# A dense graph matrix built window by window: where the chunk limits are loaded, how the keys are shifted, and how a sum is opened

### What is the reference?

```
src, dst = src[_o], dst[_o]            # 41250 edges, sorted by dst
deg = segment_sum(ew, col) + 1.0       # col = dst, row = src
norm = dinv[row] * ew * dinv[col]
agg = segment_sum(norm[:, None] * x[row], col)
```

### Which lines change?

Three things change in `dense_graph`. First, each engine keeps the limits of the coming window in two registers of its own (`bounds`): they are loaded for window 0 ahead of the loop, and `each_window` loads those of window w + 1 behind its inner loop (`set_bounds`). The table has one entry more, for the load behind the last window. Second, DVE's shift of the key table waits for the second-half key one-hot (`hot_key`) and no longer for all of the turn's one-hots, and nothing waits behind the shift; instead, the next turn's first key one-hot waits for it, by a count kept in the register `shifts`. Third, PE's opening matmul covers 2 columns, with `start=True`, and the closing one goes: the opening matmul of the next window signals that a window is done, and one matmul into bank 7 does so for the last.

```
-        lim_i = sb("lim_i", [1, NWIN], I32)
+        lim_i = sb("lim_i", [1, NWIN + 1], I32)
...
-        def each_window(eng, w, begun, work):
-
-            first, end = limits(eng, w)
-            with eng.Fori(first, end, GR) as ch:
+        def bounds(eng, name):
+
+            pair = [eng.alloc_register(name + n) for n in ("_first", "_end")]
+            set_bounds(eng, pair, 0)
+            return pair
+
+        def set_bounds(eng, pair, w):
+
+            for r, value in zip(pair, limits(eng, w)):
+                eng.reg_mov(r, value)
+
+        def each_window(eng, w, pair, begun, work):
+
+            with eng.Fori(eng.snap(pair[0], min_val=0, max_val=NC_E - 1), eng.snap(pair[1], min_val=1, max_val=NC_E), GR) as ch:
                 work(ch, count(eng, begun))
                 eng.reg_add(begun, begun, 1)
+            set_bounds(eng, pair, w + 1)
...
-            nc.vector.scalar_tensor_tensor(lim_i[:], lim1[:, 1], float(PACK), lim1[:, 0], ALU.mult, ALU.add).then_inc(lims, 1)
+            nc.vector.memset(lim_i[:, NWIN:], PACK)
+            nc.vector.scalar_tensor_tensor(lim_i[:, 0:NWIN], lim1[:, 1], float(PACK), lim1[:, 0], ALU.mult, ALU.add).then_inc(lims, 1)
             dve.wait_ge(lims, 1)
             begun = counter(dve, "begun_dve")
+            pair = bounds(dve, "bounds_dve")
+            shifts = counter(dve, "shifts")
+            dve.sem_inc(moved, 1)
...
+                    if h == 0:
+                        dve.wait_ge(moved, dve.snap(shifts, min_val=0, max_val=NWIN) + 1)
                     nc.vector.tensor_tensor(pairs(G[:, h, :, :]), for_each_chunk(key_iota[:].rearrange("p a w -> p (a w)"), T * WIN // 2),
-                                            pair_for_all(key[:, h], T * WIN // 2), ALU.is_equal)
+                                            pair_for_all(key[:, h], T * WIN // 2), ALU.is_equal).then_inc(hot_key, 1)
...
             with dve.Fori(0, NWIN) as w:
-                each_window(dve, w, begun, one_hots)
-                dve.wait_ge(hot_dve, count(dve, begun) * 2 + 2)
+                each_window(dve, w, pair, begun, one_hots)
+                dve.wait_ge(hot_key, count(dve, begun) * 2)
                 nc.vector.tensor_scalar(key_iota[:], key_iota[:], float(WIN), None, ALU.add).then_inc(moved, 1)
-                dve.wait_ge(moved, w + 1)
+                dve.reg_add(shifts, shifts, 1)
...
                     pe.wait_ge(win_out, w + 1)
-                    nc.tensor.matmul(ps[:, 5 + half, :], zero_b[:, 0:128], zero_b[:], start=True, stop=True)
-                    each_window(pe, w, begun, windows(5 + half))
-                    nc.tensor.matmul(ps[:, 5 + half, 0:2], zero_b[:, 0:128], zero_b[:, 0:2], start=False, stop=True,
-                                     skip_group_check=True).then_inc(win_done, 1)
+                    nc.tensor.matmul(ps[:, 5 + half, 0:2], zero_b[:, 0:128], zero_b[:, 0:2], start=True, stop=True).then_inc(win_done, 1)
+                    each_window(pe, w, pair, begun, windows(5 + half))
+            nc.tensor.matmul(ps[:, 7, 0:2], zero_b[:, 0:128], zero_b[:, 0:2], start=True, stop=True).then_inc(win_done, 1)
...
             def copy_out(w, bank):
-                act.wait_ge(win_done, w + 1)
+                act.wait_ge(win_done, w + 2)
```

More of the change, by code:

```diff
@@ L259, in dense_graph @@
             sem("hot_one"), sem("hot_dve"), sem("hot_act"), sem("used"), sem("win_done"), sem("win_out"))
-        copied, copied_act, moved = sem("copied"), sem("copied_act"), sem("moved")
+        copied, copied_act, moved, hot_key = sem("copied"), sem("copied_act"), sem("moved"), sem("hot_key")
         block = c.enter_context(nc.Block(no_gpsimd_drain=True))
@@ L310, in _ @@
             begun = counter(pool, "begun_pool")
+            pair = bounds(pool, "bounds_pool")
             def fetch(ch, at):
@@ L321, in _ @@
             with pool.Fori(0, NWIN) as w:
-                each_window(pool, w, begun, fetch)
+                each_window(pool, w, pair, begun, fetch)
         @block.vector
@@ L448, in _ @@
             begun = counter(pe, "begun_pe")
+            pair = bounds(pe, "bounds_pe")
             def windows(bank):
@@ L491, in _ @@
             begun = counter(act, "begun_act")
+            pair = bounds(act, "bounds_act")
             def last_part(ch, at):
@@ L504, in last_parts @@
             def last_parts(w):
-                each_window(act, w, begun, last_part)
+                each_window(act, w, pair, begun, last_part)
             def copy_out(w, bank):
-                act.wait_ge(win_done, w + 1)
+                act.wait_ge(win_done, w + 2)
                 for i, dense in enumerate((MT, CT)):
```

### What did one profiled run look like?

How to read it: one execution, slowest core, us unless ns; L and a number is a source line. 1 busy time by engine, 2 the same in 40 slices (tenths; PEclk the granted TensorE clock), 3 DMA queues, 4 the chain that set the end, 5 groups by cost and what they waited for, 6 DMA issues and landing times. The chain is left out here.

```text
span 1811.0 us, 24872 instructions
## 1 busy us (share of the span) xinstructions
PE 1465.1 (81%) x8595; PEld 1141.0 (63%) x8596; DVE 1044.4 (58%) x1865; ACT 517.6 (29%) x1225; POOL 219.9 (12%) x328
## 2 busy tenths in 40 slices
PE   4777777899387737962888887999959899999997
PEld 2566666675184315532777774555537898988887
DVE  6677667446741136998999987431164453264254
ACT  2466665000211104101555552220021222132122
POOL 0122221030202000000000005000008201111200
PEclk9999999899757977985999998999979999999999
DMA  5000001002536962320122101100012100000011
GB/s 146 0 0 0 0 0 38 6 9 87 205 99 245 389 216 96 66 60 0 40 45 57 29 14 63 28 1 0 0 20 61 36 10 27 27 18 10 27 43 44
DMA packets 77519, 102.48 MB, mean 57 GB/s; under 512 B 33042, under 2 KB 57743, under 8 KB 76311
## 3 DMA queue, kind: packets, MB, share of 16 engines
q1 hardware_dynamic: 75386, 93.13, 17.3%
q0 software_dynamic: 1280, 6.29, 1.0%
q10 hardware_dynamic: 770, 1.92, 0.4%
HBM read 90.33 MB, written 11.01 MB: 56 GB/s over the span
## 5 line engine op out<-in xcount | busy, mean ns | idle before, releaser
L1380 PE MATMUL ps<-B,gat_room 125*125 125x97 f32 x1600 | 197.1, 280 | 84.3 <-DVE gat_room L1340 84.3
L1380 PEld LDWEIGHTS ps<-B,gat_room 125*125 125x125 f32 x1600 | 184.5, 192 | 97.3 <-DVE gat_room L1340 94.9
L460 PE MATMUL ps<-gat_room,g_A 125*128 125x250 bf16 x1600 | 181.5, 271 | 56.8 <-ACT g_A L501 56.8
L460 PEld LDWEIGHTS ps<-gat_room,g_A 125*128 125x128 bf16 x1600 | 152.3, 98 | 87.3 <-ACT g_A L501 71.8
L501 ACT ACTIVATE g_A<-g_A,g_act_edges 125x128 bf16<-125x128 bf16 x400 | 127.7, 390 | 87.2 <-DVE g_A L392 87.1
L1144 DVE CUSTOM_DVE_ANT_0 g_junk<-g_srow,MN 125x1250 bf16<-125x1250 f32 x90 | 138.2, 1536 | 5.2 <-DMA g_srow<-ald 2.4
L1335 ACT ACTIVATE gat_room<-gat_room,g_scol 125x1250 f32<-125x1250 f32 x80 | 106.9, 1338 | 104.5 <-DVE gat_room L1329 104.5
L1329 DVE SCALAR_TENSOR_TENSOR gat_room<-g_ab,g_scol 125x1250 f32<-125x1250 f32 x80 | 120.5, 1508 | 3.6 <-PE ps L1380 3.1
L1340 DVE SCALAR_TENSOR_TENSOR gat_room<-gat_room,CT 125x1250 f32<-125x1250 f32 x80 | 116.2, 1452 | 1.3 <-ACT gat_room L1335 1.3
L392 DVE TENSOR_TENSOR g_A<-g_lo_iota,g_mine 125x512 bf16<-125x512 int16 x100 | 42.1, 421 | 73.1 <-issue 68.3
L1722 POOL CAST a_wh<-a_raw 128x768 fp32r<-128x768 f32 x24 | 23.7, 986 | 485.4 <-PE ps L1752 250.7
(11 more groups left out here) (347 smaller groups left out, 2932.6 us busy)
## 6 DMA issues: line engine op xcount, KB each, us to landing
expert_w<-in_L_ffn_wo_dram SPq DMA_DIRECT2D x14, 1152.0 KB, 14.1
expert_w<-in_L_ffn_wi_dram SPq DMA_DIRECT2D x10, 1152.0 KB, 13.2
g_ab<-abd SPq DMA_DIRECT2D x9, 1093.8 KB
gat_room<-in_L_ffn_wi_dram SPq DMA_DIRECT2D x6, 1152.0 KB, 15.7
g_srow<-ald SPq DMA_DIRECT2D x9, 546.9 KB
c_fold_w<-in_L_gnn_W_dram SPq DMA_DIRECT2D x12, 384.0 KB, 4.4
gat_room<-in_L_gnn_W_dram SPq DMA_DIRECT2D x4, 1152.0 KB, 6.8
a_raw<-in_L_ffn_Wqk_dram SPq DMA_DIRECT2D x12, 384.0 KB, 3.5
```

Source lines behind the costliest of these rows:

```text
L460: last = nc.tensor.matmul(sums[:, off:off + T * WIN], A[:, h, i, g, :], G[:, h, g, :], start=False, stop=True, skip_group_check=True)
L1380: last = nc.tensor.matmul(ps[:NT, bank, at:at + C + 1], P[:, i % PR, t * NT:(t + 1) * NT], hx[:, s, h, :], start=(s == 0 and t % GO == 0), ...
```

### How fast was the old version?

| | us |
| --- | --- |
| median of 3 runs | 1803.55 |
| lowest and highest of them | 1792.58, 1804.47 |
| the profiled execution, its own time | 1812.21 |
| its span, first to last instruction | 1811.0 |
| the loop over the windows, within that span | 250.33 |

### What was predicted before the run?

DVE's serial instruction stream was taken to bound the loop. Cutting the turn from 4.97 to 4.05 us saves 48 x 0.92 = 44 us, so 1803.5 - 44 = 1759.5 us, range 1746 to 1776.

### Did it help?

Change in run time: -2.8%.

The changed kernel takes 1754.99 us (median of 4 runs, 1749.76 to 1763.51), the kernel before 1804.01 us (4 runs). The ratio is 0.972, with a 95% interval from 0.967 to 0.977. The prediction was 1759.5 us, in a range from 1746 to 1776, against a median of 1803.55. The profiled execution of the changed kernel has a span of 1756.2 us, 54.8 us less than before.

What follows compares the result with a forecast made beforehand.

Steps and rivals of the forecast that it cites:

- What bounds the loop: Loop in `dense_graph`: no engine is full; DVE's own serial instruction stream sets the 4.97 us turn, with 68.3 us "issue" idle.
- The load stretch beneath the vector work: DVE's 0.7 us of address, load and arithmetic moves under its vector work; cover just sufficient, key shift starts where it did.
- the load is slower there: Rival: DVE's load takes 568 ns beside a busy engine; turn 4.31 us, gain 32 us, 1772 us; chance 0.07.
- waits until DVE is empty: Rival: DVE's load starts only once the engine is empty; turn 5.03 us, 3 us more, 1806 us; chance 0.10.
- 1820 us: Rival: DVE's load waits for an empty engine and also costs 568 ns; turn 5.3 us, +16 us; chance 0.03.
- From the shift to the next one-hot: DVE's sequencer without a wait behind the key shift: 0.1 addition, 0.3 outer loop, 0.4 us up to the source one-hot.
- the 4.05 of the sum: Forecast turn of DVE's loop, 4.05 us (4.0 to 4.15), 0.92 us less than before.
- The floor of 3.9 us: Shortest turn, since DVE's second source one-hot needs all 32 previous matmuls; would be worth 51 us.
- A sequencer that passes a waiting instruction: Rival: DVE's sequencer doesn't stand at waits; turn 3.9 us, gain 51 us, 1752 us; chance 0.10.
- What would show it: Changed profile: source one-hot every 4.05 us, loop end near 263 us, DVE idle near 0.5 us a turn, still "issue".
- the signs I gave for being wrong: Load starting only after the products, shift clearly behind them, or source one-hot's idle time put down to PE or GpSimd.
- The whole time: Whole kernel: 44 us off the 1803.5 us median gives 1759.5 us; a profile like the earlier one gives 1768.

Runs made afterwards that it cites:

- e6: Changed kernel, but DVE loads the next window's limits twice in a row behind its inner loop: turn 4.82 us, 1797.25 us.
- e2: Kernel before with only the waits around the key shift changed, limits still loaded at each window's head: turn 4.05 us, 1762.26 us.
- e5: Changed kernel, but DVE loads the next limits between the second half's key one-hot and the wait for its source one-hot: turn 3.81 us, 1752.38 us.
- e7: The changed kernel run again with no edit: turn 3.97 us, 1760.63 us.
- e4: Changed kernel with PE's opening matmul over 512 columns again: turn 3.97 us, 1753.85 us.

### Why was the prediction right, point by point?

*What bounds the loop.* Right. The idle time before the source one-hots fell by 47.3 us and the loop by 47.5, with DVE, ACT and GpSimd as busy as before; e6 shows from the other side that a longer chain costs its own length in every turn.

*The load stretch beneath the vector work.* Right, and at least as tight as the prediction put it. It had 1.2 to 1.25 us from the loop's counter (154.8 on the clock of the earlier trace rows) to the shift (156.0 to 156.05); the changed kernel has 1.25 (153.11 to 154.36), and the shift follows the products by 0.03 us. In e2, where no load stands ahead of it, the shift starts 0.08 us before the record of the products ends (153.37 against 153.45), so the stretch reaches some 0.1 us beyond its cover. The load took 304 ns at the median over 51, as in the earlier trace rows, now beside a working engine. That the load is slower there, or waits until DVE is empty, were the rivals that ended at 1772, 1806 and 1820 us; this row and the load's start at 153.4 exclude them. (The 1806 has a slip: 157.0 + 0.8 - 152.72 is a turn of 5.08 and not 5.03, which would have made 1809.)

*From the shift to the next one-hot.* The term that was mis-sized: 0.77 us in the prediction, 0.66 measured (154.36 to 155.02). I had taken 0.1 for the addition to `shifts` and, in the outer loop's 0.3, 0.07 for its increment; the rows have one fused instruction of 52 ns (L423) for both. With the shift 0.03 later than I put it, the 4.05 of the sum become 3.97, and the gain 48 x 0.994 = 47.7 us in place of 44.

*The floor of 3.9 us.* Wrong, without effect on the forecast. The rows give 158.17 - 154.32 = 3.85, which I rounded up, and I kept the distance between the two halves' one-hots fixed at 1.60 us. In e5 the second half comes 1.73 us after the first. PE is released by the first half, and so it starts 0.14 us behind the second half's one-hot (150.05 to 150.19) and not 0.25 (154.32 to 154.57 in the earlier trace rows): 0.14 + 3.61 + 0.04 make 3.79 in this turn, 3.81 at the median.

*A sequencer that passes a waiting instruction* (1752 us): excluded as the reason, though its time is close to the measured one. L293 in the changed kernel starts at 153.11, just when the second half's source one-hot has ended at 153.06, so the sequencer does stand at the wait. The loop's second turn shows it without any instruction between: L408 waits 2.45 us for matmuls there, from the end of L406 at 60.92 to 63.37, and the register instruction right behind it (L411) starts at 63.39. The Trainium skill, Perfetto Trace Analysis, section "DVE / Act Engine Instruction", has the sequencer ready for the next instruction once it has pushed a waiting one; the trace doesn't show that for a register instruction behind a waiting one, in either kernel.

*What would show it.* One of the signs I gave for being wrong did appear: the profile puts the idle time before the source one-hot down to GpSimd's L330 and no longer to "issue". It is the name of what came last, not the cause. That copy is for the second half of the next turn; it ended at 154.83, 0.2 us before the one-hot. In e5 a first-half one-hot starts at 152.11, before the same copy has begun (152.15), so it can't be what it waits for. In e6, where the copy is long over, the same 0.44 us are called "issue".

*The whole time.* 49 us by the medians, 5 more than the 44 of the forecast; 3.7 of these are the term above (47.7 - 44). The median of the same kernel in e7, 1760.63, is 5.6 us higher. The loop explains 47.4 of the 54.8 us between the two profiles (the next stage's reduction starts at 310.46 and at 263.09 us); the other 7.4 lie behind the loop, where e4, whose turn is the same, shows none and e7 shows 16.3. So they are not the change's. The granted clock differs between the profiles there; that it is the whole cause of the 7.4 is not shown.

### What carries over to other kernels?

When an engine idles and the profile finds nothing that it waits for, read the register, branch and load instructions of its sequencer in order of time: the turn may be set by that chain, and the question is then which wait keeps the sequencer from starting the next turn's bookkeeping beneath the engine's work. Two edits that each let it start earlier need not add up; removing one wait without moving the load (e2) gave 44 of the 48 us. Put a load where the sequencer stands anyway (e5), and ask at once who is late next.

### What did the runs show of the hardware that was not expected?

In this chain a register instruction costs about twice its own time: on DVE the stretch from the shift to the next source one-hot has five register instructions of 52, 56, 114, 63 and 52 ns by their rows, 0.34 us in all, and takes 0.66 us. And one and the same kernel, run twice, spent 93 us of the same stretch at a mean granted clock of 0.50 and of 0.69. Counted from the reduction, the second profile is 15.5 us ahead behind that stretch and 8.9 us at the end, so it loses part of it again later; a single profile of this kernel can't tell a difference of that size from the change.
